# Two of four experts' rows transposed by VectorE's 32x32 block transposes and SBUF-to-SBUF transfers in place of TensorE

**Profile.** The page is one execution under the profiler, slowest core; times in us unless marked ns, Lnnn a source line. Parts: engine busy times, 40 slices in busy tenths (PEclk is TensorE's granted clock), DMA queues, the critical chain, the costliest instruction groups (busy, mean ns, idle before and its releaser), DMA issues.

```text
span 210.6 us, 2742 instructions
## 1 busy us (share of the span) xinstructions
PE 203.1 (96%) x890; PEld 159.0 (76%) x890; DVE 147.5 (70%) x298; ACT 99.6 (47%) x157; POOL 103.8 (49%) x82
## 2 busy tenths in 40 slices
PE   7989999999999999989999999999999999999991
PEld 2448667787788788778888888888888888888870
DVE  0399999979978664899867988862775642841832
ACT  3699999978954544114280323622543420132100
POOL 2000489686975768785769270629041044238200
PEclk9999999999999999999999999999999999999999
DMA  6999939266792916729998279653433644620106
GB/s 186 382 421 409 421 116 251 71 191 196 112 230 34 212 67 81 115 61 250 336 312 249 30 238 373 267 193 97 107 145 126 277 138 160 159 95 0 50 0 205
DMA packets 15201, 38.77 MB, mean 184 GB/s; under 512 B 2768, under 2 KB 2768, under 8 KB 14160
## 3 DMA queue, kind: packets, MB, share of 16 engines
q1 hardware_dynamic: 12080, 34.10, 46.6%
q0 software_dynamic: 2816, 4.20, 13.1%
q10 hardware_dynamic: 288, 0.26, 0.5%
HBM read 30.16 MB, written 8.40 MB: 183 GB/s over the span
## 4 chain that ended last, share of the span: by engine, by line
PE 55%; DMA 18%; DVE 11%; issue 5%; ACT 5%; POOL 4%; POOLq 0%; SPq 0%
PE bank L1709 31%; PE bank L1723 16%; DMA x_sb<-y_table,ff_row 7%; DMA y_table<-val 4%; DMA ff_row<-f_table,f_row 4%; POOL x_sb L833 3%; DMA wide_raw<-in_W_t 3%; PE bank L1670 3%; PE bank L1696 3%; PE bank L1659 3%; DVE val L1262 2%; DVE top L1268 2%; DVE found L1272 2%; DVE hexp L1243 2%; ACT hexp L946 1%
## 5 line engine op out<-in xcount | busy, mean ns | idle before, releaser
L1709 PE MATMUL bank<-acts,ring 128*128 128x512 f32 x288 | 67.9, 391 | 0.0
L1709 PEld LDWEIGHTS bank<-acts,ring 128*128 128x128 f32 x288 | 53.7, 188 | 11.1
L1645 PE MATMUL bank<-wide,acts 128*128 128x512 f32 x192 | 48.1, 405 | 0.2 <-DVE acts L1251 0.2
L808 POOL TENSOR_TENSOR ring<-ring_raw,ring 128x1024 fp32r<-128x1024 f32 x13 | 32.3, 2487 | 28.9 <-ACT ring L939 19.4
L1645 PEld LDWEIGHTS bank<-wide,acts 128*128 128x128 f32 x192 | 35.8, 188 | 11.1 <-issue 3.6
L1723 PE MATMUL bank<-ring,wide 128*128 128x512 f32 x144 | 34.1, 392 | 0.0
L833 POOL DMA_INDIRECT x_sb<-y_table,ff_row x16 | 27.3, 1709 | 11.3 <-DMA ff_row<-f_table,f_row 4.6
L1723 PEld LDWEIGHTS bank<-ring,wide 128*128 128x128 f32 x144 | 26.8, 188 | 5.5
L939 ACT CAST ring<-ring_raw 128x1024 fp32r<-128x1024 f32 x24 | 25.1, 1053 | 8.7 <-DMA ring_raw<-in_gate_up_t 6.6
L1670 PE MATMUL bank<-ring,first_xnT 128*128 128x512 f32 x96 | 23.5, 395 | 0.6 <-DVE first_xnT L1303 0.6
L814 POOL TENSOR_TENSOR acts<-hexp,acts 128x512 fp32r<-128x512 f32 x8 | 10.8, 1443 | 22.1 <-ACT acts L963 22.1
(11 more groups left out here) (85 smaller groups left out, 235.3 us busy)
## 6 DMA issues: line engine op xcount, KB each, us to landing
ring_raw<-in_gate_up_t SPq DMA_DIRECT2D x16, 512.0 KB, 6.4
x_sb<-in_x SPq DMA_DIRECT2D x4, 1024.0 KB, 13.4
ring_raw<-in_down_t SPq DMA_DIRECT2D x8, 512.0 KB, 6.7
y_table<-val SPq DMA_DIRECT2D x16, 256.0 KB, 3.8
out<-x_sb SPq DMA_DIRECT2D x16, 256.0 KB, 4.2
val<-in_x SPq DMA_DIRECT2D x4, 1024.0 KB
ctxT<-in_ctx_t SPq DMA_DIRECT2D x4, 256.0 KB, 6.9
wide_raw<-in_W_t SPq DMA_DIRECT2D x2, 512.0 KB, 7.3
```

Of the source, the lines that this page charges most:

```text
L808: nc.gpsimd.tensor_tensor(ring[:, r % RING, LO, :], ring_raw[:, r % RING, LO, :], ring[:, r % RING, HI, :].bitcast(F32), ALU.subtract).the ...
L1645: last = nc.tensor.matmul(bank[Y_BANK[n]][:, :], hT[:, b % 2, c, w, t * P:(t + 1) * P], W1p[:, c, v, :], start=False, stop=(c == KC - 1 an ...
L1709: last = nc.tensor.matmul(bank[(UP_BANK if half else GATE_BANK)[KC * e + c]][:, :], ring[:, r % RING, w, col:col + P], xnT[:, (e - 1) % 2, ...
```

**Old kernel.**

| what | value |
|---|---|
| time, median of 3 runs | 211.8 us (211.53 to 212.78) |
| span of the profiled execution | 210.6 us |
| granted TensorE clock, mean | 0.999 |
| TensorE busy | 203.1 us (96%) |
| VectorE busy | 147.5 us (70%) |
| ScalarE busy | 99.6 us (47%) |
| GpSimd busy | 103.8 us (49%) |
| transposes of `xn` on TensorE, all experts | 64, first at 50.2, last at 151.3 us |
| DMA, mean over the span | 184 GB/s, 38.77 MB |

**Reference program.**

```python
def _L0_ffn_ref(x, gate_up_proj, down_proj):
    B, N, H = x.shape                      # 4, 512, 512
    E, _, two_I = gate_up_proj.shape       # 4 experts, I = 512
    x4 = x.reshape(B, N // E, E, H)
    gu = jnp.einsum('bgeh,ehd->bged', x4, gate_up_proj)
    gate, up = (gu[..., :I], gu[..., I:])
    inter = jax.nn.silu(gate) * up
    out = jnp.einsum('bgei,eih->bgeh', inter, down_proj)
    return out.reshape(B, N, H)

x = x + xattn(ctx_512, layernorm(x), ...)  # two GAT layers, 8 heads of 64
x = x + _L0_ffn_ref(layernorm(x), gate_up_proj, down_proj)
```

**Patch.** For e = 2 and e = 3 TensorE's `turn_xn` is gone, with its PSUM banks. VectorE turns each 32x32 block of a normalized tile in place of it (`block_xn`, into `blocks`), and sixteen transfers for each expert (`move_xn`, 64 KB each, in pieces of 512 bytes, on SyncE's queue) carry the blocks to the partitions where they belong, into `acts_raw`, which lies over the low half of `acts`. ScalarE then rounds, and VectorE subtracts, one chunk of 128 features over all 512 rows at a time (`moved_xn`, `moved_low`). The columns of the moved tiles are in another order, which `silu_of` and `inner` undo by reading PSUM with a stride. The programs of VectorE, ScalarE, GpSimd (one `x2_inverse` is earlier), SyncE and TensorE are reordered around this, and many waits of TensorE are left out.

```diff
--- before.py
+++ after.py
@@ -32,6 +32,7 @@
 P = 128
 RING = 9
 HEXP = 4
+Q = 32
 YB = 3
 WARM = 8
 HI, LO = 0, 1
@@ -460,7 +461,8 @@
 
         raw = ExitStack()
         sb = sb_in(raw)
-        sb("raw_before", [P, BEFORE_WIDE])
+        sb("raw_before_acts", [P, B * E * D])
+        acts_raw = sb("acts_raw", [P, 2, KC, 2, D])
         wide_raw = sb("wide_raw", [P, KC, 2, D])
         ring_raw = sb("ring_raw", [P, RING, 2, 2 * D])
         raw.close()
@@ -472,6 +474,12 @@
         first_sil = sb("first_sil", [P, 2, D])
         first_xnT = sb("first_xnT", [P, 2, KC, 2, P], F32R)
         first.close()
+
+        again = ExitStack()
+        sb = sb_in(again)
+        sb("again_before", [P, BEFORE_CTX + 4 * KC * P + 2 * D])
+        blocks = sb("blocks", [P, D // Q, B, Q])
+        again.close()
 
         gsb = sb_in(stack)
         gen = {
@@ -511,7 +519,7 @@
         bank = [stack.enter_context(nc.psum_tensor(f"bank{i}", [P, 512], F32)) for i in range(8)]
         Z_BANK = (0, 1, 2, 3, 4, 5, 6, 1, 4, 7, 6, 0, 4, 6, 3, 7)
         Y_BANK = (7, 0, 2, 3, 5, 1, 2, 3, 7, 5, 0, 1, 2, 6, 5, 0)
-        XN_BANK = (4, 3, 3, 3, 2, 5, 3, 4, 4, 5, 1, 2, 6, 4, 3, 0)
+        XN_BANK = (4, 3, 3, 3, 2, 5, 3, 4)
         GATE_BANK = (4, 7, 5, 6, 2, 5, 2, 3, 3, 2, 7, 4, 6, 3, 3, 7)
         UP_BANK = (1, 2, 0, 0, 6, 0, 6, 0, 0, 6, 2, 0, 5, 6, 0, 1)
         IN_BANK = (6, 1, 1, 3)
@@ -683,6 +693,18 @@
             def store_f(b):
                 sp.wait_ge(f_made, E * (b + 1))
                 sp.dma_start(f_rows[b], f_row[:, b, :]).then_inc(f_stored[b], 16)
+
+            def move_xn(e):
+                if e == 2:
+                    sp.wait_ge(y_done, E * B)
+                else:
+                    sp.wait_ge(up_done, 2 * KC)
+                sp.wait_ge(xn_blocked, B * (e - 1))
+                for i in range(P // Q):
+                    for q in range(P // Q):
+                        src = blocks[Q * i:Q * (i + 1), :, :, :].rearrange("r (k q) b t -> r k q (b t)", q=P // Q)
+                        sp.dma_start(acts_raw[Q * q:Q * (q + 1), (e - 1) % 2, :, LO, i * P:(i + 1) * P],
+                                     src[:, :, q, :]).then_inc(xn_moved[e - 2], 16)
 
             def store_out(e, b):
                 sp.wait_ge(out_made, B * e + b + 1)
@@ -758,6 +780,7 @@
             store_out(0, 1)
             load_r(12)
             again_w()
+            move_xn(2)
             load_r(18)
             load_r(13)
             load_r(15)
@@ -768,6 +791,7 @@
             load_r(17)
             load_r(19)
             load_r(16)
+            move_xn(3)
             store_out(1, 0)
             load_r(20)
             again_x(1)
@@ -912,10 +936,10 @@
             x2_inverse(3, 0)
             r_low(12)
             r_low(13)
+            x2_inverse(3, 2)
             r_low(14)
             r_low(16)
             r_low(17)
-            x2_inverse(3, 2)
             r_low(18)
             all_maxima()
             r_low(21)
@@ -987,13 +1011,12 @@
                         act.wait_ge(up_done, b - 1)
                     nc.scalar.copy(first_xnT[:, b % 2, :, HI, :], turned).then_inc(xnT_hi, 1)
                 else:
-                    if e == 1:
-                        act.wait_ge(y_done, E * (B - 1))
-                    if e == 2:
-                        act.wait_ge(y_done, E * B)
-                    if e == 3:
-                        act.wait_ge(up_done, 2 * KC)
+                    act.wait_ge(y_done, E * (B - 1))
                     nc.scalar.copy(xnT[:, (e - 1) % 2, :, HI, b * P:(b + 1) * P], turned).then_inc(xnT_hi, 1)
+
+            def moved_xn(e, k):
+                act.wait_ge(xn_moved[e - 2], 16 * 16)
+                nc.scalar.copy(xnT[:, (e - 1) % 2, k, HI, :], acts_raw[:, (e - 1) % 2, k, LO, :]).then_inc(xnT_hi, 1)
 
             def first_silu(b):
                 act.wait_ge(gate_done, b + 1)
@@ -1021,7 +1044,11 @@
                 elif c == 0:
                     act.wait_ge(h_lo, len(H_LO_DVE))
                     act.wait_ge(h_lo_pool, KC * B - len(H_LO_DVE))
-                nc.scalar.activation(sil[:, c, :], bank[GATE_BANK[n]][:, :], ACT.Silu).then_inc(silu_made, 1)
+                gated, dst = bank[GATE_BANK[n]][:, :], sil[:, c, :]
+                if e >= 2:
+                    gated = gated.rearrange("p (i b t) -> p b i t", b=B, t=Q)
+                    dst = dst.rearrange("p (b i t) -> p b i t", b=B, t=Q)
+                nc.scalar.activation(dst, gated, ACT.Silu).then_inc(silu_made, 1)
 
             def inner_high(e, c):
                 n = KC * e + c
@@ -1163,31 +1190,31 @@
             r_high(9)
             silu_of(1, 0)
             r_high(10)
-            turned_xn(2, 0)
             inner_high(1, 0)
             silu_of(1, 1)
             r_high(11)
             silu_of(1, 2)
             r_high(12)
             inner_high(1, 1)
-            turned_xn(2, 1)
-            turned_xn(2, 2)
+            moved_xn(2, 0)
+            moved_xn(2, 1)
+            moved_xn(2, 2)
+            moved_xn(2, 3)
             inner_high(1, 2)
-            turned_xn(2, 3)
             silu_of(1, 3)
             inner_high(1, 3)
             r_high(13)
             r_high(14)
             r_high(15)
-            turned_xn(3, 0)
             r_high(16)
             silu_of(2, 0)
+            moved_xn(3, 0)
+            moved_xn(3, 1)
+            moved_xn(3, 2)
+            moved_xn(3, 3)
             r_high(17)
             silu_of(2, 1)
-            turned_xn(3, 1)
             inner_high(2, 0)
-            turned_xn(3, 2)
-            turned_xn(3, 3)
             r_high(18)
             silu_of(2, 2)
             inner_high(2, 1)
@@ -1290,7 +1317,9 @@
 
             def normalize(e, b):
                 dve.wait_ge(rstd_made, b + 1 if e == 0 else B + 2 * (e - 1) + b // 2 + 1)
-                if e > 0:
+                if e == 3:
+                    dve.wait_ge(xn_blocked, b + 1)
+                elif e > 0:
                     dve.wait_ge(xn_turned, B * (e - 1) + b + 1)
                 nc.vector.tensor_scalar(xn[:, b, :], x_sb[:, b, e, :], x2mv[:, e, b, 0:1], rstd[:, e, b:b + 1],
                                         ALU.subtract, ALU.mult).then_inc(xn_made, 1)
@@ -1303,6 +1332,20 @@
                 nc.vector.tensor_tensor(parts[:, :, LO, :], turned, parts[:, :, HI, :].bitcast(F32), ALU.subtract)\
                     .then_inc(xnT_lo, 1)
 
+            def block_xn(e, b):
+                dve.wait_ge(xn_made, B * e + b + 1)
+                if e == 2:
+                    dve.wait_ge(up_done, B)
+                else:
+                    dve.wait_ge(xn_moved[0], 16 * 16)
+                nc.vector.transpose(blocks[:, :, b, :], xn[:, b, :].rearrange("p (j t) -> p j t", t=Q))\
+                    .then_inc(xn_blocked, 1)
+
+            def moved_low(e, k):
+                dve.wait_ge(xnT_hi, B * e + k + 1)
+                nc.vector.tensor_tensor(xnT[:, (e - 1) % 2, k, LO, :], acts_raw[:, (e - 1) % 2, k, LO, :],
+                                        xnT[:, (e - 1) % 2, k, HI, :].bitcast(F32), ALU.subtract).then_inc(xnT_lo, 1)
+
             def first_inner(b):
                 dve.wait_ge(silu_made, b + 1)
                 dve.wait_ge(up_done, b + 1)
@@ -1320,7 +1363,12 @@
                 n = KC * e + c
                 dve.wait_ge(silu_made, n + 1)
                 dve.wait_ge(up_done, n + 1)
-                nc.vector.tensor_tensor(sil[:, c, :], bank[UP_BANK[n]][:, :], sil[:, c, :], ALU.mult)\
+                dst = sil[:, c, :]
+                wide_up = bank[UP_BANK[n]][:, :]
+                if e >= 2:
+                    dst = dst.rearrange("p (b i t) -> p b i t", b=B, t=Q)
+                    wide_up = wide_up.rearrange("p (i b t) -> p b i t", b=B, t=Q)
+                nc.vector.tensor_tensor(dst, wide_up, dst, ALU.mult)\
                     .then_inc(in_made, 1)
 
             def inner_low(e, c):
@@ -1538,27 +1586,32 @@
             r_low(8)
             ctx_maximum()
             normalize(2, 0)
+            block_xn(2, 0)
             x2_stats(2, 3)
             x2_moments(2, 2)
             inner(1, 0)
             normalize(2, 1)
+            block_xn(2, 1)
             first_inner_low(3)
             x2_moments(2, 3)
+            normalize(2, 2)
+            block_xn(2, 2)
+            normalize(2, 3)
+            block_xn(2, 3)
             output(0, 2)
             x2_stats(3, 0)
             inner(1, 1)
-            normalize(2, 2)
             small_maxima()
             x2_moments(3, 0)
             x2_stats(3, 1)
-            normalize(2, 3)
-            turned_low(2, 0)
             x2_moments(3, 1)
             output(0, 3)
             r_low(11)
-            turned_low(2, 1)
             x2_stats(3, 2)
-            turned_low(2, 2)
+            moved_low(2, 0)
+            moved_low(2, 1)
+            moved_low(2, 2)
+            moved_low(2, 3)
             inner_low(1, 0)
             x2_stats(3, 3)
             inner_low(1, 1)
@@ -1568,24 +1621,27 @@
```

(56 more changed lines are left out.)

**Estimate beforehand.** The prediction took TensorE, without a gap from about 90 us, to bound the kernel: 211.8 - 3.5 (transposes removed) + 1.3 (waits for moved rows) = 209.6 us, range 207.9 to 213.8.

**After the run.** Slower: a run takes 2.2% more time than it did.

| | before | after |
|---|---|---|
| time, median | 212.29 us | 217.05 us (216.47 to 217.89) |
| ratio, 95% interval | | 1.0219 (1.0184 to 1.0253) |
| span of the profiled execution | 210.6 us | 215.4 us |
| mean granted TensorE clock | 0.999 | 0.980 |
| TensorE waits for its data after 100 us | none | 4.3 and 1.7 us |

One of the four executions of the kernel before fell in a slower state (217.14 us) and the ratio leaves it out; the median of the other three is 211.8 us.

A forecast was written before the change was run, and what follows sets the result against it.

The forecast's parts named there:

- The saving: TensorE, gapless from about 90 us: eight groups of four transposes at 0.44 us each leave it, saving 3.5 us.
- The time of the issues: SyncE, expert three: three issues take 1.33 us, so sixteen take about 7 us, to 121 or 122 us.
- the landing behind it: Expert three's last transfer lands at 124 to 126 us, read from 3.8 us for a 256 KB transfer.
- The block transposes: VectorE, expert three: four block transposes, each guessed at the length of another pass over 512 columns, 0.7 us.
- the tiles were blocked on time: VectorE, expert three: rows normalized by about 114 us, all tiles blocked by 114 to 115 us.
- The first wait: First down projection: could begin at 126.1 us, first inner-product remainder pushed to about 128.5; TensorE waits 1 to 2.5 us.
- The clock: TensorE's granted clock behind a gap: the prediction had no term for a lower clock.
- Expert four: Transfers leave near 141 us, land near 150; ScalarE stands in them ahead of the second silu, costing 0 to 1 us.
- the gate of expert three: TensorE, ten us after the first down projection: this gate waits for nothing more.
- No room on VectorE: VectorE around expert three's moved rows also carries a 2.27 us maximum, so there is no room to recover.
- The sum: Whole kernel: 211.8 less 3.5 us saved plus 1.3 us of waits gives 209.6 us.
- The strongest way to slower: 512-byte pieces take twice as long, ScalarE and VectorE stall twice, TensorE loses some 3 us at each expert: 214 us.

**Why the time rose where a fall to 209.6 us was predicted.**

The main cause: SyncE issued the sixteen transfers of each expert one after another, in 11.4 and 10.7 us, so the moved rows came late, and VectorE and ScalarE stood in their fixed programs waiting for them with TensorE's next inputs behind. TensorE waited 4.3 and 1.7 us and lost another 2.6 us at its lower clock. With nothing changed but who issues, half of the transfers on ScalarE, the same kernel took 209.68 us, 1.4% faster than the one before (ratio 0.9856, 0.9823 to 0.9889), instead of 217.05 us, 2.2% slower.

**The saving: right.** The prediction took eight groups of four transposes at 0.44 us each out of a gapless TensorE, 3.5 us. With the issues split, the span was 208.0 us and the one wait left was 0.9 us: 210.6 - 3.5 + 0.9 = 208.0.

**The time of the issues: too low.** The prediction scaled three loads issued in 1.33 us to 7 us for sixteen transfers; it was 11.4 us, 0.6 to 0.7 each. The number of pieces is not the reason: with 32 pieces in a transfer instead of 128, sixteen took 10.75 us. The guess for the landing behind it was too high (the last landed after 2.0 us), so the two errors met in part: predicted were 124 to 126 us, measured was 126.1. The block transposes, guessed at 0.7 us, took 0.71. That the tiles were blocked on time, at 113.2 us for a forecast of 114 to 115, is partly luck: the normalization that the forecast was read from (113.60 us, 2.40 us long) ends at 116.0 us, not at 114, and only the new order of VectorE's program made all four earlier.

**The first wait: mis-sized, and this step failed first.** The prediction saw the right instruction, the first low part of the inner product, behind the four moved remainders on VectorE, and put it at 128.5 us; it came at 129.15. It put TensorE's arrival at 126.1; it was 125.6. From these the wait is 4.3 us. The text said 1 to 2.5, which even its own times do not give: a pass of 0.7 us from 128.5 ends at 129.2, 3.1 us behind 126.1. The start of the releasing pass was used where its end counts. The sum then took 1.3 us for both experts, near the low end of the 1 to 3.5 us that the two waits of the text add to; measured were 6.0 us.

**The clock: left out altogether.** Behind the 4.3 us gap the granted clock was 0.50, the 1.2 GHz level, and 45 matmuls took 13.00 us instead of 10.36. That the gap alone does it is shown by the kernel before with one added wait: a gap of 4.9 us, then a clock of 0.59 and 0.56 in the stretches around the restart, 36 matmuls in 11.36 instead of 8.46 us, and 219.01 us in all (ratio 1.0327). The Trainium skill, "TensorE: Matmul & The Clock Gate", section "HAM oscillation — how this bites in real kernels", tells of a TensorE that waits for data and starts its next work at the lower clock; by that page a wait costs more than its length. These traces agree for gaps of 2.8, 3.7, 4.2, 4.3 and 4.9 us, while gaps of 0.8, 0.9, 1.7 and 2.0 us were followed by full clock.

**Expert four: low.** Predicted were transfers from 141 us, a landing near 150 and 0 to 1 us of waiting; they went out at 143.1, landed at 155.3 and cost 1.7 us, though the first gap and the lower clock had already moved TensorE back by some seven microseconds. The issues cost here what they cost for expert three. Two statements held: the gate of expert three, behind that down projection, waited for nothing more, and no ring load held TensorE.

**No room on VectorE: not the cause.** With the same late transfers, but VectorE's first two low parts ahead of the moved rows and one silu of ScalarE's ahead of its wait, the kernel took 212.27 us (ratio 1.001, 0.9974 to 1.0047) and had no gap at the down projection. So the engines had the time, and the order of their programs turned the lateness into TensorE's wait. A gap of 2.8 us was left at expert four's gate, with 1.7 us lost at the lower clock behind it. Putting two more of ScalarE's roundings ahead removed that gap but gave 216.18 us: a load that waits for VectorE's statistics behind the moved rows came late, and a ring piece behind it held TensorE for 4.2 us. The gap at the gate had hidden this one.

**The sum.** Predicted: -3.5 + 1.3 = -2.2 us. Measured in the spans: -3.5 + 4.3 + 1.7 + 2.6 = +5.1, less 0.4 us by which TensorE's gapless work began earlier in this execution (89.9 instead of 90.3 us), is +4.7; the spans differ by 4.8. Of what the sum lacked, 4.7 us are the waits and 2.6 us the clock.

The strongest way to slower that the prediction named, 3 us lost at each expert and 214 us in all, had the right form, stalls of ScalarE and VectorE, for another reason (long flight of small pieces) and without the clock. Its 6 us of waiting equal the 6.0 us measured, but that is luck: they fell as 4.3 and 1.7 us, and the 2.6 us that it lacks are the clock.

**What to carry to other kernels.**

Price a fan of transfers by the number of issues on one queue, from a row of a like transfer, and ask which idle engine can issue half: the trace of the changed kernel shows it as one engine's queue almost without a pause between the last input and the landing. Wherever a wait for a late thing is put into an engine's program, look at every instruction behind it up to the landing, on that engine and on those that follow it, and move those that TensorE needs ahead. If the sum leaves TensorE a gap of some microseconds, add the lower clock behind it: here 1.7 to 2.9 us on top of gaps of 2.8 to 4.9 us. When a gap is removed, look for one that it hid.

**What the runs showed of the hardware.**

- One transfer of 64 KB between partitions held SyncE's queue for 0.60 us (median of 32, 0.59 to 1.14), and landed 2.0 us after its issue began (median, 4.3 at most); on ScalarE's queue the issue was 0.63 us. Two queues issue at once: eight and eight took 5.6 and 5.3 us in the same stretch. The Trainium skill, "DMA: Bandwidth & Descriptors", section "Issuing engines are not separate DMA queues", states that issuing on several engines saves only the sequencer's time, "which is usually small relative to the DMA itself"; here it was not small, as sixteen issues took 11.4 us and the flight of the last 2.0 us. Of the 5.2 us by which two engines issued sooner, 3.1 us were left at the landing. "Perfetto Trace Analysis" of the Trainium skill, section "DMA Optimizations", advises that balancing transfers over the engines that can issue them may help where the issuing engine, and not the data, is the limit; the runs agree, with 209.68 us for two issuing engines and 217.05 us for one.
- Fewer and larger transfers are not as good as they look: with four of 256 KB the last took 5.55 us to land.
- A block transpose of a 128x512 fp32 tile on VectorE took 0.71 us, about as long as its plain passes over such a tile (0.68 us).
- The loss at the lower clock behind a gap did not simply follow its length: 1.7 us behind gaps of 2.8 and 3.7 us, 2.6 us behind 4.3 us, and 2.9 us behind 4.2 and 4.9 us.
